# One-core language-model tower: norm chains reordered, gates by Tanh, second expert products with rows on partitions

## What was changed

- *Residual rows.* `u_h0` is made by GpSimd, after the weighted values and ahead of the remainders of w1, in place of ScalarE between its squares.
- *Norm chains.* VectorE takes the statistics from PSUM; ScalarE's copy to `h1` comes after them, and the norm waits for it. The steps of the tiles have another order on TensorE, VectorE and ScalarE. The table of Gelu is loaded behind the last exponential.
- *Gates.* Of two chosen logits the gates are `0.5 (1 + tanh((l - l')/2))`. So the maximum, the exponential and the reciprocal go; ScalarE takes Tanh ahead of its fourth Gelu. The gates stay with the class rows on partitions.
- *Second product.* `down(e, i)` has `hid` of one tile as the stationary operand and the weights as 128 columns, so its result has class rows on partitions. The twelve of expert e-1 (three tiles by four f) follow the four `up` of expert e. Results go to four banks in turn. VectorE multiplies each tile's result with its gate and adds it to `acc`, which began with the base rows (`base_rows`) and 24 products of bias and gate (`weigh_bias`, from `b2_rows`, a load of its own). The last expert's tiles go into the table one by one (`make_table`). The turning of gates and base rows, the gate copies, GpSimd's sums and the products with the identity go.
- `hid` lies in the attention's `prob` in place of the buffer of w1. The output's groups start with another bank.

```diff
+        gate = sb("gate", [P, NT, E])
...
+        acc = sb("acc", [P, NT, D])
...
+        hid = prob_flat[:, 0:2 * FT * ROWS].rearrange("p (k t r) -> p k t r", k=2, t=FT)
...
+            sp.dma_start(b2_rows[:].rearrange("p e d -> p (e d)"), b2.to_broadcast([P, E * D])).then_inc(b2_in, 16)
...
+            pool.wait_ge(base_coef, 1)
+            for i in range(NT):
+                G.tensor_scalar(u_h0[:, i], h0[:, i], base_scale[:, i:i + 1], base_shift[:, i:i + 1], ALU.mult,
+                                ALU.add).then_inc(u_ready, 1)
...
             def take_residual(i):
-                act.wait_ge(att_done, i + 1)
+                act.wait_ge(mean_read, i + 1)
                 nc.scalar.activation(h1[:, i], ps[:, att_bank(i), 3 * P:4 * P], ACT.Copy).then_inc(h1_ready, 1)
...
-            residual_base(0)
             squares(3)
-            residual_base(1)
             squares(4)
             spread_near(0)
...
             exps(2, 0)
+            turn_heads(0)
             exps(2, 1)
-            turn_heads(0)
             exps(2, 2)
             exps(2, 3)
+            nc.scalar.activation(warm2[:], iota_part[:], ACT.Gelu)
             take_residual(0)
             turn_heads(1)
             take_rows(0)
+            turn_heads(2)
             take_residual(1)
-            turn_heads(2)
             take_rows(1)
             take_residual(2)
             take_rows(2)
-            act.wait_ge(shifted_ready, 1)
-            nc.scalar.activation(e_exp[:], shifted[:], ACT.Exp).then_inc(gexp_ready, 1)
...
-            nc.scalar.activation(warm2[:], iota_part[:], ACT.Gelu)
...
             for e in range(E):
                 for f in range(FT):
                     n = e * FT + f
+                    if n == 3:
+                        act.wait_ge(gap_ready, 1)
+                        nc.scalar.activation(pair_tanh[:], pair_gap[:], ACT.Tanh).then_inc(tanh_ready, 1)
                     act.wait_ge(up_done, n + 1)
                     if e >= 2:
-                        act.wait_ge(down_done, n - 2 * FT + 1)
+                        act.wait_ge(down_done, NT * (e - 1))
                     nc.scalar.activation(hid[:, e % 2, f], ps[:, n % 4, 0:ROWS], ACT.Gelu,
                                          bias=b1_col[:, e, f:f + 1]).then_inc(gelu_ready, 1)
...
             def residual(i):
                 dve.wait_ge(att_done, i + 1)
-                dve.wait_ge(h1_ready, i + 1)
-                moments(h1[:, i], i, stats3, mv3)
+                V.bn_stats(stats3[:, i], ps[:, att_bank(i), 3 * P:4 * P]).then_inc(mean_read, 1)
+                dve.wait_ge(mean_read, i + 1)
+                step(V.bn_aggr(mv3[:, i], stats3[:, i]))
+                settle()
...
             def double_norm(i):
                 dve.wait_ge(rstd3_ready, 2 * i + 1)
+                dve.wait_ge(h1_ready, i + 1)
...
             def base_rows(i):
                 dve.wait_ge(rstd3_ready, 2 * i + 2)
-                step(V.tensor_scalar(w_ln[:, i], h1[:, i], mv3[:, i, 0:1], rstd3[:, i, 0:1], ALU.subtract, ALU.mult))
+                step(V.tensor_scalar(acc[:, i], h1[:, i], mv3[:, i, 0:1], rstd3[:, i, 0:1], ALU.subtract, ALU.mult))
                 settle()
-                V.tensor_tensor(base[:, i], h1[:, i], w_ln[:, i], ALU.add).then_inc(base_ready, 1)
+                V.tensor_tensor(acc[:, i], h1[:, i], acc[:, i], ALU.add).then_inc(acc_step, 1)
...
             normalise_heads(0)
             for k in range(PAIRS):
                 shift(2, k)
+            normalise_heads(1)
             dve.wait_ge(small_in, 16 * SMALL)
             residual(0)
-            normalise_heads(1)
+            normalise_heads(2)
             double_norm(0)
-            normalise_heads(2)
             residual(1)
             split_rows(0)
...
-            step(V.tensor_reduce(top[:, :, 0], logit[:], AX.X, ALU.max))
-            settle()
-            V.tensor_tensor(shifted[:], logit[:], top[:].to_broadcast([P, NT, E]), ALU.subtract).then_inc(shifted_ready, 1)
...
+            step(V.scalar_tensor_tensor(out=pair_logit[:], in0=rank[:], scalar=2.0, in1=logit[:], op0=ALU.is_lt,
                                         op1=ALU.mult))
+            step(V.tensor_scalar(pair_half[:], rank[:], 2.0, 0.5, ALU.is_lt, ALU.mult))
+            settle()
+            step(V.tensor_reduce(pair_sum[:, :, 0], pair_logit[:], AX.X, ALU.add))
+            settle()
+            V.scalar_tensor_tensor(out=pair_gap[:], in0=pair_sum[:].to_broadcast([P, NT, E]), scalar=-0.5, in1=logit[:],
+                                   op0=ALU.mult, op1=ALU.add).then_inc(gap_ready, 1)
+            dve.wait_ge(tanh_ready, 1)
+            step(V.scalar_tensor_tensor(out=gate[:], in0=pair_tanh[:], scalar=1.0, in1=pair_half[:], op0=ALU.add, op1=ALU.mult))
+            def weigh_bias(e, i):
+                dve.wait_ge(acc_step, NT * (e + 1))
+                V.scalar_tensor_tensor(out=acc[:, i], in0=b2_rows[:, e], scalar=gate[:, i, e:e + 1], in1=acc[:, i],
+                                       op0=ALU.mult, op1=ALU.add).then_inc(acc_step, 1)
+            def weigh(e, i):
+                m = e * NT + i
+                dve.wait_ge(down_done, m + 1)
+                if e >= 1:
+                    dve.wait_ge(weighed, m - NT + 1)
+                V.scalar_tensor_tensor(out=acc[:, i], in0=ps[:, 4 + m % 4, 0:D], scalar=gate[:, i, e:e + 1],
+                                       in1=acc[:, i], op0=ALU.mult, op1=ALU.add).then_inc(weighed, 1)
+            def make_table(i):
+                dve.wait_ge(weighed, NT * (E - 1) + i + 1)
+                V.tensor_copy(tab[:, i, 0], acc[:, i]).then_inc(table_ready, 1)
+                dve.wait_ge(table_ready, 2 * i + 1)
+                V.tensor_tensor(tab[:, i, 1], acc[:, i], tab[:, i, 0].bitcast(F32), ALU.subtract).then_inc(table_ready, 1)
...
             base_rows(2)
...
             class_ids()
             settle()
+            dve.wait_ge(b2_in, 16)
+            for e in range(E):
+                for i in range(NT):
+                    weigh_bias(e, i)
+            dve.wait_ge(acc_step, NT * (E + 1))
+            for e in range(E - 1):
+                for i in range(NT):
+                    weigh(e, i)
+                one_hot(e)
             one_hot(HOT_STEPS - 1)
...
+            for i in range(NT):
+                weigh(E - 1, i)
+                make_table(i)
...
             def output(i):
-                pe.wait_ge(headst_ready, i + 1)
                 if i == 0:
                     pe.wait_ge(small_in, 16 * SMALL)
                 pe.wait_ge(u_ready, i + 1)
-                M(ps[:, att_bank(i), 3 * P:4 * P], heads_t[:, i], wm_sb[:], start=True, stop=False)
-                M(ps[:, att_bank(i), 3 * P:4 * P], ident[:], u_h0[:, i], start=False, stop=True).then_inc(att_done, 1)
+                pe.wait_ge(headst_ready, i + 1)
+                M(ps[:, att_bank(i), 3 * P:4 * P], ident[:], u_h0[:, i], start=True, stop=False)
+                M(ps[:, att_bank(i), 3 * P:4 * P], heads_t[:, i], wm_sb[:], start=False, stop=True).then_inc(att_done, 1)
...
             weighted(1, 1)
             turn_back(0)
             weighted(1, 2)
+            weighted(1, 3)
             output(0)
-            weighted(1, 3)
-            weighted(2, 0)
-            weighted(2, 1)
-            weighted(2, 2)
+            for k in range(PAIRS):
+                weighted(2, k)
             turn_back(1)
-            weighted(2, 3)
             output(1)
+            turn_back(2)
             turn_rows(0)
-            turn_back(2)
             route(0)
             output(2)
             turn_rows(1)
...
+            def down(e, i):
+                m = e * NT + i
+                if i == 0:
                     pe.wait_ge(w2_in[e // 2], 32)
...
+                    if e == 0:
+                        pe.wait_ge(logit_read, NT)
+                    pe.wait_ge(gelu_ready, FT * (e + 1))
+                if m >= 4:
+                    pe.wait_ge(weighed, m - 3)
+                for f in range(FT):
+                    mm = M(ps[:, 4 + m % 4, 0:D], hid[:, e % 2, f, tile(i)], w2_f[:, e, f], start=(f == 0), stop=(f == FT - 1))
+                mm.then_inc(down_done, 1)
...
             for e in range(1, E):
                 for f in range(FT):
                     up(e, f).then_inc(up_done, 1)
...
+                for i in range(NT):
+                    down(e - 1, i)
+            for i in range(NT):
+                down(E - 1, i)
...
             pe.wait_ge(hot_out, HOT_STEPS)
...
-                pe.wait_ge(table_ready, 2 if g < 7 else 4)
+                pe.wait_ge(table_ready, 4 if g < 7 else 6)
...
```

More of the change, by code:

```diff
@@ L56, with build @@
 UNITS = NT * PAIRS
-GR = LOW + E
 HT = 2 * B
-def build(nc, x, weight, end_ids, columns, wv, wm, b_r, w1, ffn_columns, w2, out):
+def build(nc, x, weight, end_ids, columns, wv, wm, b_r, w1, ffn_columns, b2, w2, out):
     ctx = ExitStack()
@@ L184, in build @@
         rank = sb("rank", [P, NT, E])
[L185 to L198, removed]
```

(36 more changed lines are left out.)

120 lines of the change are left out of this document (13 added, 107 removed).

## What the kernel has to compute

```
h = layernorm(x) * ln_g + ln_b
gates = softmax(top2(h @ w_r.T + b_r))
hid = gelu(h @ W1[e] + b1[e])             # 128 -> 512
mixed = sum over chosen e of gate_e * (hid @ W2[e] + b2[e])     # 512 -> 128
out = x + mixed
```

## The kernel as it stood

| what | value |
|---|---|
| median of 3 runs | 102.84 us (102.8 to 103.25) |
| profiled execution, own time | 103.02 us |
| its span, first to last instruction | 101.0 us |
| TensorE busy (matmul) | 84.8 us, 84% |
| VectorE, ScalarE, GpSimd busy | 57.8, 54.9, 31.3 us |
| chain that ended last, by engine | TensorE 61%, VectorE 16%, ScalarE 13%, DMA 3% |
| costliest line of the chain | L1220, second expert product, 21% |

### Its profile

One profiled execution on the slowest core, in us unless ns is written; L12 is line 12 of the kernel. 1 busy time (PEld: TensorE's weight loads), 2 busy tenths in 40 slices (PEclk: granted clock), 3 DMA queues, 4 the chain that ended last, 5 costly groups with the idle time before them and its releaser, 6 DMA issues.

```text
span 101.0 us, 1448 instructions
## 1 busy us (share of the span) xinstructions
PE 84.8 (84%) x437; PEld 68.0 (67%) x437; DVE 57.8 (57%) x174; ACT 54.9 (54%) x120; POOL 31.3 (31%) x65
## 2 busy tenths in 40 slices
PE   0065899997998972879999999999999999989940
PEld 0043469665998951857788777777777776779930
DVE  1599999889795664559345050413223138269970
ACT  0746397999987132019725566565646463128850
POOL 6832230399996412400000032505050514000000
PEclk9999999999999999555589999999999999999999
DMA  0589999274000000000000000000000000003774
GB/s 5 61 286 403 334 290 290 59 256 162 10 0 0 0 0 0 0 0 0 6 0 0 0 0 0 0 0 0 0 0 0 6 0 0 0 3 114 301 298 118
DMA packets 8167, 7.59 MB, mean 75 GB/s; under 512 B 1440, under 2 KB 6240, under 8 KB 8032
## 3 DMA queue, kind: packets, MB, share of 16 engines
q1 hardware_dynamic: 7440, 7.41, 23.6%
q10 hardware_dynamic: 720, 0.10, 0.6%
HBM read 5.40 MB, written 2.11 MB: 74 GB/s over the span
## 4 chain that ended last, share of the span: by engine, by line
PE 61%; DVE 16%; ACT 13%; DMA 3%; issue 3%; POOL 1%; DVEq 0%
PE ps L1220 21%; PE ps L1305 7%; PE ps L1209 6%; PE ps L1210 6%; PE ps L1211 6%; ACT prob L544 4%; PE ps L1139 3%; DMA ends_i<-in_end_ids 3%; DVE prob L847 2%; DVE prob L725 2%; ACT prob L555 2%; PE ps L1074 2%; PE ps L1232 1%; ACT hn_t L567 1%; ACT L642 1%
## 5 line engine op out<-in xcount | busy, mean ns | idle before, releaser
L661 ACT ACTIVATE w_f<-ps,ffn_cols 128x384 f32<-128x384 f32 x32 | 18.2, 580 | 16.0 <-PE ps L1211 15.9
L1220 PE MATMUL ps<-w_f 128*128 128x384 f32 x64 | 26.0, 496 | 0.0
L1209 PE MATMUL ps<-hn_hi,w_hi 128*128 128x384 f32 (+2 forms) x35 | 21.6, 616 | 1.4 <-DVE hn_lo L885 1.2
L510 POOL TENSOR_TENSOR acc<-acc,term 128x384 f32<-128x384 f32 x6 | 8.7, 1442 | 34.4 <-DVE term L970 34.4
L970 DVE SCALAR_TENSOR_TENSOR term<-ps,ffn_cols,gate_bc 128x384 f32<-128x384 f32 (+2 forms) x9 | 5.1, 571 | 22.9 <-PE ps L1220 15.9
L1210 PE MATMUL ps<-hn_lo,w_hi 128*128 128x384 f32 (+2 forms) x35 | 12.8, 365 | 0.0
L1211 PE MATMUL ps<-hn_hi,w_lo 128*128 128x384 f32 (+2 forms) x35 | 12.6, 361 | 0.0
L1220 PEld LDWEIGHTS ps<-w_f 128*128 128x128 f32 x64 | 11.9, 193 | 0.9
L1209 PEld LDWEIGHTS ps<-hn_hi,w_hi 128*128 128x128 f32 x35 | 7.8, 222 | 5.8 <-DVE hn_lo L885 1.3
L1210 PEld LDWEIGHTS ps<-hn_lo,w_hi 128*128 128x128 f32 x35 | 7.9, 227 | 3.8 <-issue 0.3
L458 POOL TENSOR_TENSOR w_lo<-w_f,w_hi 128x512 fp32r<-128x512 f32 x8 | 10.0, 1289 | 0.0
(11 more groups left out here) (185 smaller groups left out, 132.2 us busy)
## 6 DMA issues: line engine op xcount, KB each, us to landing
w_f<-in_w SPq DMA_DIRECT2D x4, 512.0 KB, 6.8
w_f<-in_w SPq DMA_DIRECT2D x8, 256.0 KB, 6.9
out_y<-w_f SPq DMA_DIRECT2D x6, 256.0 KB, 2.6
cls_all<-cls_dram SPq DMA_DIRECT2D x1, 1024.0 KB, 4.8
out_y<-w_f SPq DMA_DIRECT2D x4, 128.0 KB, 2.3
wm_sb<-in_wm ACTq DMA_DIRECT2D x1, 64.0 KB, 2.4
emb<-in_weight SPq DMA_DIRECT2D x1, 32.0 KB, 2.8
ffn_cols<-in_ffn_columns ACTq DMA_DIRECT2D x1, 24.0 KB, 5.3
```

The source lines that it names most:

```text
L510: G.tensor_tensor(acc[:], acc[:], term[:, e % 2], ALU.add).then_inc(acc_ready, 1)
L661: nc.scalar.activation(hid[:, e % 2, f], ps[:, n % 4, 0:ROWS], ACT.Gelu, bias=b1_col[:, e, f:f + 1]).then_inc(gelu_ready, 1)
L1209: M(dst, w1_hi[:, e, c], hn_hi[:, rows], start=True, stop=False)
L1220: M(ps[:, 4 + e % 2, 0:ROWS], w2_f[:, e, f], hid[:, e % 2, f], start=(f == 0), stop=(f == FT - 1)).then_inc(down_done, 1)
```

## Measured

Faster: a run takes 5.1% less time than it did.

The changed kernel takes 97.73 us (median of 4 runs, 97.15 to 98.45) beside 102.94 for the kernel before: ratio 0.9494, 95% interval 0.9426 to 0.9562. A second series of 6 gave 97.51 and 0.9476 (0.943 to 0.9523). Forecast were 96.6 and a range of 95.2 to 98.7: direction and range held, the point was 1.1 us too early. The profiled execution's own time is 97.65, its span 95.9.

What follows compares the result with a forecast made beforehand. TensorE alone bounds from 51.0 to 87.1 us, with norm chains leaving it idle earlier. The output line starts at 83.3 instead of 89.54: 103.02 - 6.2 = 96.8, less 0.18 for the median: 96.6 us; range 95.2 to 98.7.

Steps and rivals of the forecast that it cites:

- first case: Whole kernel: full clock under the first expert, or a low one that costs nothing; 96.6 us, chance 0.57.
- Residual rows: ScalarE's squares: moving these rows to GpSimd shortens VectorE's wait of 0.71 us by half, 0.35; GpSimd's operations stay hidden.
- Norm chains: Attention's end: statistics from PSUM and new order start the first expert 1.9 us earlier, with the residual rows at 38.65.
- Table load: ScalarE: Gelu's load of 1.28 us behind the last exponential costs nothing; without that cover 1.3 us on the path.
- To the gates: First expert to gates: last split at 41.0, 3.2 us earlier; gates at 44.85; first weighing done at 53.95.
- Bias rows: VectorE behind the gates: 24 bias-and-gate products take 7.1 us, to 53.6; TensorE waits 2.3 us at the full level.
- Loop: Expert loop: blocks of twelve second products at 2.68 us, gaining only 0.09 an expert; last product ends at 82.3.
- End: After the last second product: tables stand 0.9 us later, the output line starts at 83.3, where 2.4 lay between before.
- The first: Low clock from 40.8 to 51.0 brings TensorE to the fifth second product at 55.3: +1.3, 97.9 us; clock chance 0.2.
- Its second form: Clock falls after TensorE's mid-loop standstill, low for 3.4 us, half of that lost: 98.3 us; clock chance 0.2.
- own range: First case's 95.4 to 98.0: bias rows -0.9 to +1.3, residual rows -0.35 to +0.35, the end ±0.3.
- Tanh needs no load of its own: Rival at the gates claimed the opposite: two table loads of 1.28 us, gates 1.3 later, 97.9 us; chance 0.06.

Runs made afterwards that it cites:

- experiment 8: As experiments 7, but residual rows made on ScalarE between its squares again, as in the kernel before: 93.52 us, ratio 0.907.
- experiments 12: As Experiments 9 (old norm order), but the load of Gelu's table stands behind the last turned rows on ScalarE: ratio 0.9262, 95.2 us; median of all seven 95.48.
- experiments 7: Changed kernel with bias rows in the loop, one-hot runs earlier, unread filling products in the norm chains, and Tanh behind the fourth Gelu: 93.19 us, ratio 0.9042.
- Experiments 9: As experiments 7, but norm chains in the old order on all three engines and statistics from ScalarE's copy: 96.54 us, ratio 0.939.
- experiment 1: Changed kernel with each expert's bias rows in the loop, behind the weighing of the expert before, instead of all ahead of the first weighing: 99.15 us, ratio 0.9668.
- experiment 4: Changed kernel with the two one-hot runs between the last two experts' weighings made two experts earlier: 97.61 us, ratio 0.9483.
- experiments 2: Changed kernel with 13 unread products of 128x512 filling TensorE's idle time in the norm chains: 96.93 us, ratio 0.9423; mean of all six 97.5.
- experiment 3: Changed kernel with bias rows in the loop and the unread filling products in the norm chains: 95.56 us, ratio 0.9316.
- experiment 6: Changed kernel with bias rows in the loop, one-hot runs earlier and the unread filling products in the norm chains: 94.38 us, ratio 0.9136.
- 10: As experiments 7, but bias rows one expert further ahead in the loop, so none stands between the last two weighings: 93.04 us, ratio 0.9052.
- experiment 5: Changed kernel with bias rows in the loop and one-hot runs earlier, no filling: median 95.98 us, ratio 0.9153; three executions 94.28 to 94.42.

## Looking back

### Why the prediction was right, and where it wasn't

The gains in the norm chains, the loop and the end came as forecast. The point of 96.6 belonged to a first case, with the full clock under the first expert or a low one that costs nothing, which got a chance of 0.57. What came was a clock that costs time (0.2), and 97.73 lies in the range because the range took in the prices of the rivals.

- *Residual rows*: 0.35 forecast, 0.33 in experiment 8, which is within what differs between executions. A row on GpSimd takes 0.44 (three in 1.31), not 0.37; it is hidden, as said.
- *Norm chains*: 1.9 forecast for the order, 2.0 to 2.3 between experiments 12 and 7. The first expert starts at 38.82, 0.17 late.
- *Table load*: hidden, as said, but by the new order only. Experiments 9 and 12 show what it costs without that cover: 1.3.
- *To the gates*: **the step that failed.** "So the place is 54.0 in either case, and it is VectorE's." The low clock was put on TensorE's line alone, and from 40.8 us on, as before. But VectorE's line runs through TensorE too: nine products and a turning stand ahead of the last split, the routing ahead of the last logits. And the norm chains ended earlier, so the clock fell earlier, at 39.1, and caught these products. The split's difference starts at 41.89 instead of 41.0, the gates at 45.76 instead of 44.85. From the first expert's start to the gates it takes 6.94 and 6.83 us in the two profiles of the changed kernel, 6.10 in experiment 1, whose clock fell two us later, and 5.90 and 5.93 in experiments 4 and 2, where it didn't fall there; forecast were 6.2. With the full clock there (experiment 4) the bias rows start 0.67 earlier than after (46.74), though that execution runs 0.37 late from the front on (25.85 for 25.48 at the square).
- *Bias rows*: 7.1 forecast, 7.26 measured; with the 0.9 and this 0.15, the place is 55.1, and it is VectorE's, as said. The forecast standstill of 2.3 us was 0.26 in the first profile, where TensorE's clock was low until 49.3, and 1.45 in the second, where it was low until 46.1 (the forecast had 48, for which no row stood). In experiments 4 and 2, at the full clock, it is 2.31, in 4 with the weighing starting at 54.04 (forecast: done at 53.95).
- *Loop*: 4.76 an expert, as forecast: 2.60 from a block's start to the next first product, 2.16 for the four first products (forecast 2.68 and 2.08). From the fifth second product to the last one's end 28.5 us (forecast 28.3).
- *End*: 0.88 (forecast 1.0). The line starts at 84.53 instead of 83.3; 1.23 late, of which 0.9 is the gates'. The execution itself is only 0.85 longer than the 96.8 forecast for it, as 0.09 less passes from that line's start to the last instruction (11.37 for 11.46), and 0.27 less outside the span (1.75 for 2.02), where the forecast had no change.
- *Rivals.* The first came near in its time (97.65 and 97.55 measured, 97.9 forecast), but not by its path: it had TensorE last at the fifth second product, at 55.3, and TensorE was there at 54.85 and 53.55, ahead of VectorE. Its second form, the fall behind the standstill, stands in the profiles of experiments 2 and 4, but in none of the changed kernel (the 98.45 of the first series has a like mean clock, 0.974; 98.3 forecast). Which of them comes varies between executions. Every fall in the profiles follows a stretch in which TensorE was partly or wholly idle, though not every such stretch is followed by a fall: the 1.45 us above were not, nor were 1.86 in experiment 3. With the norm chains filled and in the new order the clock stayed full through them in all profiles (experiments 2, 3, 6, 7, 8, 10); with the old order it fell in one in spite of the filling (12). The Trainium skill, "TensorE: Matmul & The Clock Gate", "Part 1: The HAM clock gate", says the clock is set by how busy the engine has been recently; the falls in these traces agree (1.85 us busy in the 2.70 ahead of the one at 39.1). The own range, 95.4 to 98.0, is narrower than its three terms in sum (95.05 to 98.55), and the prediction doesn't say how they were put together.
- Tanh needs no load of its own: it runs 0.22 us in the midst of the Gelus, with no load beside the one ahead of them. The Trainium skill, "ScalarE: Activation LUTs", section "What ACT_TABLE_LOAD costs", gives 2.66 us a switch; the trace shows nothing of it around Tanh, and the measurement decides. Weight loads show nothing: 276 ns mean of a record, 0.112 from one to the next.

What stays open: the 0.5 us by which executions differ ahead of 26 us (VectorE's operation that waits for the square starts between 25.39 and 25.94 in twelve profiles with the same code up to there). It limits what experiments 7, 8 and 10 can tell. Why the clock falls in one place in one execution and in another in the next is open too.

### What to carry to other kernels

Price a low clock on every engine's line that runs through TensorE's products, not on TensorE's alone, and don't leave the fall where it stood when the change moves the idle stretch ahead of it. Two lines of nearly equal length hide each other's gains: shorten both, as here 0.6 for one and a loss for the other became 3.1 for both with the one-hot runs moved (97.5 to 94.4), and look at once for what a standstill does to the clock behind it. Work taken off one crowded place (bias rows) must not land in the next (between the last weighings).

### What was not expected of the hardware

- The clock falls in different places in executions of one kernel, and a fall's price depends on the cover: 10 us at 1.2 GHz beside VectorE's bias rows cost 0.6 to 0.8 (97.5 and 97.7 for 96.9 with the filling; 0.4 to 0.5 against the 97.06 of the same kernel), 3.3 us behind the standstill 1.5. Low for 10.2 or 6.9 us there made 0.1 us of difference (97.65 and 97.55, one profile each).
- A standstill of 1.86 us ahead of the output line made the line 1.64 longer in experiment 1, with a fall of the clock in it, but not in experiment 3, whose clock had been full until then: its line takes 7.78, as do lines behind 0.73 and 0.23 (experiments 6 and 10: 7.78 and 7.77). Why some lines take 7.5 and some 7.8 at the full clock is open.
- 13 products of 128x512 that nobody reads cost nothing measurable in the gaps of the norm chains: experiment 6 takes 94.38, experiment 5 where its clock didn't fall 94.4.
